# Edge network of a graph kernel: target rows read as runs of 384 nodes and picked by TensorE, scatters in chained pairs from a ring of eight

### What does this kernel compute?

```
edge_index = stack([src, dst]);  row, col = edge_index
h = relu(layernorm(x))
x = x + segment_sum(relu(concat(h[row], h[col], edge_attr) @ W1 + b1) @ W2 + b2, row)   # edge network, hidden 256
h = relu(layernorm(x));  x = x + segment_sum(w * h[row], col) @ W.T + b
h = relu(layernorm(x));  x = x + GCN(h, hidden 512)
h = relu(layernorm(x));  x = x + relu(segment_sum(h[row], col) @ W + b)
```

### Which lines change?

All parts of the edge network stand in two versions, chosen by a flag that the kernel works out: the old one, and the new one, which is taken where any 128 edges that follow each other have targets within 384 nodes of the first.

- Targets: in place of 4 gathers, 4 plain reads of 384 rows each (196 KB) that start at the tile's first target. VectorE makes three 0/1 matrices of 128 nodes x 512 edges, and TensorE multiplies them with the rows read (12 matmuls of 128 x 128 with 32-bit operands). Statistics and scaling read the result in PSUM bank 7.
- Sums: equal sources are joined within 256 edges in place of 512: 16 passes in place of 32.
- Scatters: 8 turns after the gathers (5 before), in pairs. Two gathers, then two scatters, twice in a turn; each pair waits for the pair before it.
- W2's bias: one matmul of 512 columns in place of 4 of 128.
- Preparation: a count of 4 steps in place of 197; tables turned by TensorE in place of strided loads; the copy of `x` to `x1` issued first on ScalarE's queue, in 4000 rows in place of 800; the window lists gathered within the first turns and worked on after the edge network.

```diff
+def near_step(at):                                          # GpSimd
+    new, old = at(0), at(RING)
+    if new:
+        gate((mlp.gidx_ready, new.n + 1), (mlp.xn_ready, new.n - 3))
+    for b in range(2):
+        if new:
+            for s in (2 * b, 2 * b + 1):
+                pool.indirect_dma_start(rows4(new)[:, s, :], None, x, bass.IndirectOffsetOnAxis(ap=gidx4(new)[:, s:s + 1], axis=0))\
+                    .then_inc(mlp.loaded[new.slot(4)], 16)
+        if old:
+            if b == 0:
+                gate((mlp.out_ready, old.n + 1), (mlp.sidx_ready, old.n + 1))
+                if old.first():
+                    gate((x1_set, 112))
+            gate((mlp.scattered, 64 * old.n + 32 * b))
+            for s in (2 * b, 2 * b + 1):
+                pool.indirect_dma_start(x1, bass.IndirectOffsetOnAxis(ap=sidx8[:, old.slot(RING), s:s + 1], axis=0),
+                                        ring_rows(old)[:, 128 * s:128 * s + 128], None, compute_op=ALU.add).then_inc(mlp.scattered, 16)
+    if new and new.i is None and 2 <= new.n < 8:
+        gather_window_blocks((new.n - 2) // 3, (new.n - 2) % 3)
...
+def load_near(t):                                           # SyncE
+    firsts = [sp.value_load(first_row[0:1, bass.ds(t.n * 4 + s, 1)], min_val=0, max_val=N - NEAR) for s in range(4)]
+    wait_past(sp, expanded, t.n - 1)
+    sp.dma_start(ntmp[:, t.slot(), :], near_pad[bass.ds(t.n * 512, 512)].rearrange("(a n) -> a n", a=1).to_broadcast([128, 512]))\
+        .then_inc(near_in[t.slot()], 16)
+    for s in range(4):
+        sp.dma_start(near_nodes[t.slot()][:, s, :, :].rearrange("p j f -> p (j f)"),
+                     x[bass.ds(firsts[s], NEAR), :].rearrange("(p j) f -> p (j f)", j=CHUNKS)).then_inc(near_in[t.slot()], 16)
...
+def near_step(at):                                          # TensorE
+    one, t2, t3, t5 = at(1), at(2), at(3), at(5)
+    if one:
+        pe.wait_ge(met_ready, one.n + 1)
+        pe.wait_ge(near_in[one.slot()], 80 * (one.use() + 1))
+        wait_past(pe, mlp.xn_ready, one.n)
+        for s in range(4):
+            f = slice(128 * s, 128 * s + 128)
+            for j in range(CHUNKS):
+                ins = T.matmul(bank[7][:, f], met[j][:, f], near_nodes[one.slot()][:, s, j, :], start=(j == 0), stop=(j == CHUNKS - 1))
+        ins.then_inc(expanded, 1)
+    if t3:
...
+    if t2:
...
+    if t5:
+        pe.wait_ge(msg_split, t5.n + 1)
+        pe.wait_ge(mlp.eq_ready, t5.n + 1)
+        wait_past(pe, mlp.out_ready, t5.n)
+        for s in range(4):
+            first = 2 * (s // 2)
+            for r in (first, first + 1):
+                for part in (low, high):
+                    ins = T.matmul(bank[6][:, 128 * s:128 * s + 128], pair_eq(t5, r)[:, 128 * (s % 2):128 * (s % 2) + 128].bitcast(F32R),
+                                   part[:, t5.slot(), r, :].bitcast(F32R), start=(r == first and part is low), stop=(r > first and part is high))
+        ins.then_inc(mlp.summed, 1)
+    if t3:
...
+def near_step(at):                                          # ScalarE
+    one, t2, t3, t4, t5 = at(1), at(2), at(3), at(4), at(5)
...
+    if t5:
+        act.wait_ge(mlp.summed, t5.n + 1)
+        wait_past(act, mlp.scattered, 64 * (t5.n - RING + 1))
+        S.activation(ring_rows(t5), bank[6], ACT.Copy).then_inc(mlp.out_ready, 1)
+    if one:
+        act.wait_ge(mlp.norm_ready, one.n + 1)
+        for s in range(8):
+            of = rows4(one)[:, s, :] if s < 4 else bank[7][:, 128 * (s - 4):128 * (s - 4) + 128]
+            ins = S.activation(xn[:, s, :], of, ACT.Identity, bias=nmr[:, one.slot(), s:s + 1], scale=rstd[:, one.slot(), s:s + 1])
+        ins.then_inc(mlp.xn_ready, 1)
...
-            act.wait_ge(loads, 16 * n_const)
-            act.wait_ge(tables, 64)
-            act.dma_start(x1[0:N, :].rearrange("(a r) f -> a (r f)", a=800), x.rearrange("(a r) f -> a (r f)", a=800)).then_inc(x1_set, 16)
+            act.dma_start(x1[0:N, :].rearrange("(a r) f -> a (r f)", a=4000), x.rearrange("(a r) f -> a (r f)", a=4000)).then_inc(x1_set, 16)
```

More of the change, by code:

```diff
@@ L30 @@
 HALF = NODE_TURNS // 2
-LIST = EP // 112
+LIST = 512
+LISTS = EP // LIST
+NEAR = 384
+CHUNKS = NEAR // 128
+RING = 8
+ROW_BLOCKS = 4
 assert NODE_TURNS == 2 * EDGE_TURNS and NODE_TURNS % 4 == 0 and NP == 1024 * EDGE_TURNS
-assert LIST % BLOCK == 0 and HALF <= 128
+assert LIST % BLOCK == 0 and HALF <= 128 and LISTS <= 128 and LISTS > 97
 assert E % 2 == 0 and DUMMY <= PAD_INDEX < NR
@@ L63, in __init__, with run @@
         self.count, self.lag, self.step = count, lag, step
-def run(eng, part, oldest=4):
-    unroll = 4 if part.count == NODE_TURNS else 2
+def run(eng, part, oldest=4, unroll=None):
+    unroll = unroll or (4 if part.count == NODE_TURNS else 2)
     first = part.lag + oldest
@@ L255, in build @@
         lists_out = sem("lists_out")
[L256 to L259, removed]
+        table_psum = sem("tables_transposed")
+        near_ready = sem("near_flag_ready")
+        near_in = [sem(f"near_nodes_loaded{u}") for u in range(2)]
+        met_ready = sem("targets_met")
+        expanded = sem("target_rows_expanded")
+        x1_set = sem("x1_and_dummy_rows_set")
         targets_set = dinv_out = sem("batched_targets_or_dinv_rows_set")
         gates = sem("pool_gates")
-        sp_gates = sem("sp_gates")
         tables_f = sem("tables_float")
@@ L275, in __init__ @@
                 self.gathered = self.loaded[0:2]
-                self.row_loaded = self.loaded[2:4]
+                self.row_loaded = self.loaded[2:4] if tag != "mlp" else [sem(f"{tag}_row_loaded{u}") for u in range(2)]
                 self.row_read = sem(f"{tag}_idx_row_read")
@@ L383, in build @@
         last_rows = N - (NODE_TURNS - 1) * 512
-        full = (E // 256) * 256
-        rest = (E - full) // 2
+        rest = E - (EDGE_TURNS - 1) * 512
         n_const = 19
@@ L421, in passes, with edge_network, load_list, ring_rows @@
                             run(eng, part)
+        def edge_network(eng, near, batched):
+            eng.wait_ge(near_ready, 1)
+            flag = eng.value_load(near_flag[0:1, 0:1], min_val=0, max_val=1)
+            with eng.If(flag == 1):
+                near()
+            with eng.Else():
+                batched()
         def nothing():
             pass
+        def load_list(eng, to, of, lo):
+            rows, count = LIST, E - lo
+            eng.dma_start(to[0:96, :], of[lo:lo + 96 * rows].rearrange("(a b) -> a b", b=rows)).then_inc(lists_in, 16)
+            eng.wait_ge(pad_ready, 2)
+            eng.dma_start(to[96:97, :], of[lo + 96 * rows:lo + 97 * rows].rearrange("(a b) -> a b", a=1)).then_inc(lists_in, 16)
+            eng.dma_start(to[97:98, 0:count - 97 * rows], of[lo + 97 * rows:E].rearrange("(a b) -> a b", a=1)).then_inc(lists_in, 16)
+        def ring_rows(t):
+            return (nt if t.slot(RING) < 4 else no)[:, t.slot(RING) % 4, :]
+        def gidx4(t):
+            return gidx[:, :, :].rearrange("p u (v s) -> p (u v) s", s=4)[:, t.slot(4), :]
+        def pair_eq(t, s):
+            return eq[:, t.slot(), s // 2, 256 * (s % 2):256 * (s % 2) + 256]
         def rows4(t):
@@ L452, in _ @@
         def _(sp):
[L454 to L461, removed]
+            load_list(sp, list_i[:, 0, :], src, 0)
+            load_list(sp, list_i[:, 1, :], dst, 0)
             consts = [(w1s[:, :], m1_w1[0:128, :]), (w1d[:, :], m1_w1[128:256, :]), (w1e[:, :], m1_w1[256:320, :]),
@@ L483, in _ @@
             sp.dma_start(blocks[EP // BLOCK:, :, :].rearrange("a j b -> a (j b)"), last_blocks[:, :, :].rearrange("a j b -> a (j b)")).then_inc(blocks_out, 16)
[L485 to L493, removed]
+            sp.wait_ge(lists_out, 64)
             sp.wait_ge(zero_ready, 2)
             for to, wd in ((x1, D), (d1, DW), (s2, D), (t2, D), (s3, D)):
-                sp.dma_start(to[DUMMY:NR, :].rearrange("(p r) f -> p (r f)", r=4), zero[:, 0:4 * wd]).then_inc(dummies_set, 16)
+                sp.dma_start(to[DUMMY:NR, :].rearrange("(p r) f -> p (r f)", r=4), zero[:, 0:4 * wd]).then_inc(x1_set, 16)
             def load_idx_row(e, of, t):
@@ L673, in _, with gather_window_blocks @@
-            gather_window_blocks()
-            step, lag = edge_step(mlp, x, 8, mlp.xn_ready, x1, mout, 5, [(x1_set, 32), (dummies_set, 80)])
-            run(pool, Part(EDGE_TURNS, lag, step))
+            def gather_window_blocks(h, part):
+                if h == 0 and part == 0:
+                    gate((blocks_out, 64), (window_block_set, 2))
+                for j in range(8 * part, 8 * part + 8):
+                    pool.indirect_dma_start(window_lists(h)[:, 3 * BLOCK * j:3 * BLOCK * (j + 1)], None,
+                                            blocks[:, :, :].rearrange("a j b -> a (j b)"),
+                                            bass.IndirectOffsetOnAxis(ap=window_block[:, h, j:j + 1], axis=0))\
+                        .then_inc(blocks_in, 16)
@@ L740, in _ @@
[L740 to L750 removed]
```

(206 more changed lines are left out.)

279 lines of the change are left out of this document (156 added, 123 removed).

### What does the profiler show before the change?

The page is one execution under the profiler, slowest core; times in us unless marked ns, Lnnn a source line. Parts: engine busy times, 40 slices in busy tenths (PEclk is TensorE's granted clock), DMA queues, the critical chain, the costliest instruction groups (busy, mean ns, idle before and its releaser), DMA issues.

```text
span 6308.3 us, 116418 instructions
## 1 busy us (share of the span) xinstructions
PE 5107.1 (81%) x30219; PEld 4016.9 (64%) x30219; DVE 4063.8 (64%) x15469; ACT 2755.9 (44%) x7059; POOL 3765.1 (60%) x3601
## 2 busy tenths in 40 slices
PE   0288888888887888888899999999997787756666
PEld 0165556555555667777677777777777776645555
DVE  8244444444444899999655555555557778778887
ACT  0143333333333899999411111111112333378887
POOL 1577777777777555555433333333327777777776
PEclk9988888888888999999999999999998989989999
DMA  9533333333333566656533343334337778756666
GB/s 204 188 66 66 66 64 65 66 66 63 66 66 58 168 192 193 192 190 192 160 117 118 118 118 118 118 118 118 117 92 226 246 244 251 248 168 186 187 185 177
DMA packets 600173, 893.41 MB, mean 142 GB/s; under 512 B 180827, under 2 KB 259865, under 8 KB 599321
## 3 DMA queue, kind: packets, MB, share of 16 engines
q1 hardware_dynamic: 440870, 609.09, 31.4%
q0 software_dynamic: 158336, 232.35, 17.7%
q10 hardware_dynamic: 915, 51.38, 2.4%
HBM read 607.11 MB, written 336.52 MB: 150 GB/s over the span
## 4 chain that ended last, share of the span: by engine, by line
PE 29%; POOL 24%; issue 19%; DVE 17%; DMA 8%; ACT 1%; DVEq 1%; POOLq 0%; SPq 0%; ACTq 0%
PE bank L1571 11%; PE bank L1576 11%; POOL rows L690 9%; POOL x L658 8%; POOL rows L646 7%; PE bank_pair L1661 3%; DMA x<-mout,sidx 3%; DMA rows<-z,wgidx 2%; DVE nstats L841 2%; DVE stats L841 2%; DVE nt L1130 2%; DMA rows<-x,wgidx 2%; DVE eq L1099 2%; DVE junk L867 2%; DVE eq L737 1%
## 5 line engine op out<-in xcount | busy, mean ns | idle before, releaser
L690 POOL DMA_INDIRECT rows<-x,wgidx x1176 | 1135.8, 966 | 632.9 <-ACT xn L1262 301.3
L690 POOL DMA_INDIRECT rows<-h,wgidx x588 | 554.9, 944 | 1077.0 <-DVE wgidx L1086 915.5
L646 POOL DMA_INDIRECT rows<-in_x_dram,gidx x784 | 775.0, 988 | 285.8 <-issue 222.5
L1341 ACT ACTIVATE nhid<-bank,gb 128x512 f32<-128x512 f32 x392 | 269.3, 687 | 1380.7 <-PE bank L1576 1380.7
L841 DVE BATCH_NORM_STATS2 stats<-rows 128x6 f32<-128x128 f32 x1960 | 425.7, 279 | 624.0 <-DMA rows<-in_x_dram,gidx 532.2
L1099 DVE TENSOR_SCALAR eq<-node_no,win_key 128x352 fp32r<-128x352 f32 (+2 forms) x2352 | 766.5, 381 | 19.7 <-PE bank_pair L1642 16.6
L1256 ACT ACTIVATE sd<-mv,eps_c 128x3 f32<-128x3 f32 (+1 forms) x490 | 145.6, 297 | 1412.2 <-DVE mv L845 1405.2
L1642 PE MATMUL bank_pair<-rows,eq 128*128 128x128 f32 x4704 | 597.3, 288 | 197.5 <-DMA rows<-z,wgidx 127.7
L690 POOL DMA_INDIRECT rows<-z,wgidx x588 | 603.5, 1026 | 239.1 <-issue 168.2
L1571 PE MATMUL bank<-gw,nhid 128*128 128x128 f32 x6272 | 735.9, 276 | 1.8 <-issue 1.8
L658 POOL DMA_INDIRECT x<-mout,sidx x392 | 636.7, 1624 | 137.3 <-issue 117.6
(11 more groups left out here) (161 smaller groups left out, 9839.3 us busy)
## 6 DMA issues: line engine op xcount, KB each, us to landing
na<-x SPq DMA_DIRECT2D x392, 256.0 KB, 2.9
x<-nt SPq DMA_DIRECT2D x196, 256.0 KB
h<-no SPq DMA_DIRECT2D x196, 256.0 KB
na<-h SPq DMA_DIRECT2D x196, 256.0 KB, 3.3
nb<-dinv_rows SPq DMA_DIRECT2D x196, 256.0 KB, 3.7
z<-no SPq DMA_DIRECT2D x196, 256.0 KB
na<-z SPq DMA_DIRECT2D x196, 256.0 KB, 2.7
nb<-x SPq DMA_DIRECT2D x196, 256.0 KB, 3.5
```

Of the source, the lines that this page charges most:

```text
L646: pool.indirect_dma_start(rows[:, new.slot(), s, :], None, of, bass.IndirectOffsetOnAxis(ap=gidx[:, new.slot(), s:s + 1], axis=0))\
L690: pool.indirect_dma_start(rows4(t)[:, s, :], None, of, bass.IndirectOffsetOnAxis(ap=wgidx[:, t.slot(4), s:s + 1], axis=0))\
```

### How fast was the old version?

| what | before |
|---|---|
| median of three runs | 6307.23 us |
| profiled execution | 6310.29 us, span 6308.3 us |
| PE / DVE / ACT / POOL busy | 81% / 64% / 44% / 60% |
| window 1000 to 1800 us: PE / DVE / ACT / POOL busy | 663.68 / 365.82 / 304.71 / 638.04 us |
| same window: granted PE clock, DMA share, GB/s | 0.88, 0.36, 66 |

### What did the forecast say?

POOL bound the edge network's ring, with TensorE next; 185 us of start, 91 x 16.0 = 1456 us and a 70 us drain put node gathers near 1715, giving 5977, predicted as 5985 us (5880 to 6120, 8 in 10).

### Faster or slower?

Faster: a run takes 4.2% less time than it did.

The kernel takes 6040.8 us (6036.54 to 6046.21, four runs) where the kernel before takes 6307.88 us beside it: a ratio of 0.958, 95% interval 0.9567 to 0.9593. It is 267 us faster.

A forecast was written before the change was run, and what follows sets the result against it.

The forecast's parts named there:

- The main cause: Edge turn: POOL fills 17.9 of 18.0 us; without four gathers it needs about 13.5 and TensorE sets about 16.0.
- the wait of the picking for the scaled tiles: Edge turn: picking waits about 4 us while ScalarE copies sums and scales; W2 hides all but 1.7 us idle.
- The term for picking: TensorE's edge turn: 24 picking passes at 0.118 us each add 2.8 us.
- The rival in the forecast: Edge turns: wait drops TensorE to half clock, pairs queue behind reads; turn over 20 us, about 6350 us; slower 0.03.
- The step that failed: Preparation: no longer serial; copy to x1 runs from near 5 to 170 us, some seven turns through by 185 us.
- The drain: End of edge network: ring and window tables empty in about 70 us before the first node gather.

### Why was the prediction right, and which of its terms were off?

The forecast was 5985 us with a range of 5880 to 6120; 6040.8 us were measured.

**The main cause: POOL's time for four gathers in each turn.** The forecast said that POOL set the turn with 17.9 of 18.0 us, and that without four gathers TensorE and ScalarE would set it at about 16.0 us. The turn fell from 18.0 to 15.47 us. Putting four gathers per turn back on POOL, with all else of the change in place (the reads, the picking, the pairs, the halved sums, the new preparation), made the turn 18.03 us and the kernel 6311.25 us against 6308.6 before (ratio 0.9992 to 1.0012). Without the time that POOL saves on those gathers, nothing of the 267 us is left. The rest of the change, taken together, bought no time while POOL was the limit: with the gathers back, the first gather still came 80 us earlier than in the kernel before, but 40 us of that were gone by the last gather, and the tail after it was 38 us longer.

**What limits the turn now: the wait of the picking for the scaled tiles.** The forecast had TensorE wait about 4 us after the sum passes, while ScalarE copies the sums and scales eight tiles, with 1.7 us idle behind W2. The trace shows 1.62 to 1.71 us. With ScalarE scaling first and copying the sums after, the idle time went, TensorE was busy in all of a 500 us window, the turn took 13.84 us and the kernel 5882.34 us. On the average of 50 turns in the middle of the run it fell from 15.60 to 13.86 us, by about 1.7 us, the idle time seen. The term for picking was right too: 24 passes, forecast at 2.8 us, take 2.84 to 2.89 us when nothing holds them up.

**The rival in the forecast did not come.** It had the new wait drop TensorE to half clock and the pairs queue behind the added reads, at over 20 us a turn. The granted clock rose from 0.88, a mean of both levels (four matmul passes of W2 took 0.66 us or 1.16), to 1.00, the level of 2.4 GHz. Before, TensorE idled 1.5 to 5.0 us in one stretch ahead of W2, 3.1 us in the median turn; it idles 1.6 to 1.7 us now. The pairs did queue: their landings took 4.35 and 6.00 us beside the reads, against some 3.3 us in the tail, and fell back to a median of 3.6 us with the reads left out. But that run took 6034.21 us, and leaving the reads out beside the swapped order gave 5887.1 us, the same as the swap alone.

A second theory, formed after the result, also fell. In the changed kernel POOL waits for the pair before to land ahead of 99 of 141 pairs, and its pairs follow each other at just TensorE's pace, which looked like a second chain of the same length. With the swap the same pairs ran at 13.84 us a turn. The reads are issued when TensorE has picked, and pairs that meet them land later, so POOL's waits may simply follow TensorE's rhythm. That explanation was not isolated.

**The step that failed: the start.** The forecast had the preparation stop being serial, with "some seven of the 98 turns through by 185 us" beside the copy of `x` to `x1`. At 185 us none was: that is when the first target read was issued. TensorE's first picking began at 193 us, and the first scatter came at 278.7 us, with the gathers of eight turns done. The copy, issued first, slowed what SyncE loads: three loads of 64 KB took 25 us each to issue, against 0.4 us with the copy held back. The Trainium skill ("DMA: Bandwidth & Descriptors", section "Queues, rings and completion order") says that each DMA engine goes round its queues and takes a whole packet from one before it turns to the next. That would hold up a small load; what it would do to the queue that issues, no run here isolates. An estimate from the trace is of the same size: at 330 GB/s and some 45 KB a packet (51.78 MB in 1147 packets on ScalarE's queue), the copy sends about 11 packets per engine in 25 us, and a 64 KB load of 128 rows has 8 rows per engine. That a row counts there as a packet of its own is assumed.

Nor was the order of the copy the whole fault. With the copy held back until constants and lists had passed, the first turn's reads went out at 31.7 us, but beside the copy they had landed only at 192.8 us, so that TensorE's first picking came at 194 us, no earlier than with the copy first. The next four reads took 65 us to issue, the first scatter came at 269.6 us, and the kernel took 6031.19 us (ratio 0.956, against 0.958 for the change). In both orders the time beside the copy was of almost no use to the turns.

The forecast also gave no price to the lists of the node windows, whose 48 gathers the change moved from the preparation into the first turns. From its first gather at 174.35 us to the first scatter POOL had no gap but 0.3 us of issue per gather, and these 48 gathers took 61 of the 104 us. Whether the first turns would be shorter without them no run shows.

**The drain was under-sized.** Forecast at about 70 us, the time from the last gather to the first node gather is 106 us; in the kernel before it was 66 us, by the end of its last gather at about 1980 us. Eight turns of scatters are left then, about 12.1 us each, as nothing lies between a pair and the wait for it. But the lag of eight is not what costs: with six turns of lag the tail fell to 84 us and the last gather came 21 us later, and the kernel took 6045.23 us, no change.

The sum, set against what was measured: first scatter at 278.7, 90 turns of 15.47 (1392) and a tail of 106 give 1777 us, where the forecast had 185, 1456 and 70, or 1711. The start cost 94 us more and the tail 36 more; the turns, one fewer of them left and each 0.5 us shorter, gave 64 back.

### What carries over to other kernels?

When work is taken off the engine that sets a loop, cost the next chain through all engines, with the order in which each engine serves its turns: here one engine's order of two steps (a copy ahead of the scaling that the matmuls wait for) was worth 158 us, more than half of what the whole change gave. Do not count on running a loop's first turns beside a bulk copy that keeps the DMA engines busy: with the copy first no turn was through at its end, and holding it back until the constants had passed gave 10 us at most. A queue most of whose waits end on a transfer's landing need not be the limit; shorten what it waits beside, and see whether its pace follows.

### What did the runs show of the hardware?

- A plain load of 64 KB, issued on one queue while another moves a copy at 330 GB/s, occupied the issuing queue for 25 us; without the copy the same load took 0.4 us to issue. Four reads of 196 KB, issued in 1.9 us just after such a copy had begun, had landed only some 160 us later.
- An indirect scatter with addition of 128 rows of 512 B cost POOL 1.6 to 1.7 us on average and a gather 1.0 us in every kernel here, whether landings took 3.3 or 6.0 us.
- A pair of scatters took 3.3 us to land with nothing beside it, and 4.35 and 6.00 us in a turn with four reads of 196 KB and four gathers.
